# Four stacked graph layers on one core: the hardware loops of every engine written out unit by unit

## The chip, the cores and the metric

The kernel runs on one core of a Trainium2 chip. The metric is device time in microseconds (us) of one execution, lower is better. The core has TensorE (PE), VectorE (DVE), ScalarE (ACT), GpSimd (POOL) and SyncE (SP); each runs its own program in order and waits on semaphores for the others. SP issues nearly all DMA transfers. In the rows a name with a q at the end (DVEq, SPq) is the engine's sequencer, which executes register, branch and semaphore instructions and hands the rest to the engine.

## What is computed

32 graphs of 256 nodes with 256 features go through four residual layers. Cut to its core:

```python
x = layernorm(x + L0(x, adj))   # projection, masked softmax attention, elu
x = layernorm(x + L1(x, adj))   # 3 x: attention, layernorm, 256->1024->256 feed-forward with gelu, layernorm
x = layernorm(x + L2(x, adj))   # masked softmax attention, average
x = layernorm(x + L3(x, adj))   # projection, attention cut to its 16 largest weights per row, elu
```

Attention scores are a source term plus a target term with a leaky relu, masked by the adjacency matrix. All of it is float32; the feed-forward products are built from split operands (a high and a low part), three matmuls for one.

## The kernel before

**Blocks and units.** The layers are six blocks: block 0 (L0), blocks 1 to 3 (the three layers of L1, in the code the FFN blocks), block 4 (L2) and block 5 (L3). A unit is one pair of graphs (512 rows) in one block, so there are 6 x 16 = 96 units. Units are software-pipelined: step k works on unit k's output side (residual, layer norm, feed-forward), on the attention of unit k+1 and on the scores of unit k+2, and each engine's part of it is a function called step.

**How the steps are driven.** Each of the five programs is made by `drive(eng, step)`. Steps -2 and -1 and the first two steps of each block (four in block 0) and its last four are written straight out, with k a Python number. The steps between them run in a hardware loop (`eng.Fori`, line 278), whose body holds two steps, since buffers alternate with the unit's parity. Block 0's loop covers steps 4 to 11 of the block, four passes; the other blocks' loops cover steps 2 to 11, five passes. So 58 of the 96 units go through a loop: 8 in block 0 and 10 in each other block. 29 loop passes run on each engine.

**What k decides.** In a loop k is a register expression. A wait such as `dve.wait_ge(exps_done, g + 1)` then needs a register instruction that computes the value, and a DMA of unit k needs one for its address. Where k is a number both are constants. Helpers such as `known` and `by_rows` test `isinstance(k, int)`; the loops keep clear of every step where the answers would differ from those of the block's middle.

**Names that the steps below use.** On DVE: `weights` (lines 879 to 889, ends in a RECIPROCAL that occurs once per unit, in step k for unit k+1), `scores` (823 to 857), `residual` (957 or 970), `layer_norm` (746 to 754), `keep_inverse` (926, the first instruction of a step in blocks 0, 4 and 5), `row_sums` (872). On PE: `mix` (1202, weights times values, once per unit), `hidden` (1151 to 1153) and `down` (1166 to 1169, the feed-forward). On SP: `load_front` and `load_x` (line 357), `load_adj` (347), `store` (391).

Of the kernel before, what the change touches and what calls it, by code (L numbers as in the profile page):

```python
# [13 lines left out]
PAIRS = GRAPHS // 2  # L14
# [5 lines left out]
BLOCKS = 6  # L20
UNITS = BLOCKS * PAIRS
# [18 lines left out]
def graph_stack(nc, x, adj, w0, a0_src, a0_dst, attn_w, attn_b, w1, b1, w2, b2, g1, beta1, g2, beta2,  # L40
# [7 lines left out]
    with ctx:  # L48
# [214 lines left out]
        def drive(eng, step):  # L263


            def of(g):
                return int(g // PAIRS) if 0 <= g < UNITS else None

            def straight(k):
                step(k, k % 2, of(k - 1), of(k), of(k + 1), of(k + 2))  # L270

            for k in (-2, -1):
                straight(k)
            for b in range(BLOCKS):
                first = 4 if b == 0 else 2
                for p in range(first):
                    straight(b * PAIRS + p)
                with eng.Fori(first // 2, PAIRS // 2 - 2) as half:
                    for par in range(2):
                        step(half * 2 + (b * PAIRS + par), par, b, b, b, b)  # L280
                for p in range(PAIRS - 4, PAIRS):
                    straight(b * PAIRS + p)

        def k_is(k, n):
            return isinstance(k, int) and k == n
# [7 lines left out]
        def _(sp):  # L293
# [108 lines left out]
            def step(k, par, prev, cur, mid, front):  # L402
# [66 lines left out]
                if next_layer:  # L469
                    sp.wait_ge(chunk_split, 4 * cur + 2)  # L470
                    load_quarter(cur, 2, values, 0)

            drive(sp, step)
            ld.__exit__(None, None, None)
            sp.wait_ge(out_saved, 16 * PAIRS)
# [4 lines left out]
        def _(pool):  # L480
# [22 lines left out]
            def step(k, par, prev, cur, mid, front):  # L503
# [28 lines left out]
                if prev == FFN[-1]:  # L532
                    add_outer(k - 1, 1 - par)

            drive(pool, step)


        @block.scalar
        def _(act_e):
# [72 lines left out]
            def step(k, par, prev, cur, mid, front):  # L612
# [78 lines left out]
                if mid in FFN:  # L691
                    exps_steep(k + 2)
                    exps_flat(k + 2, front)

            drive(act_e, step)


# [694 lines left out]
```

## Time and profile before

| what | value |
|---|---|
| median of 3 runs | 2127.99 us (2125.98 to 2131.23) |
| the profiled execution | 2130.57 us, span 2129.0 us |
| PE busy | 1932.9 us, 91% |
| DVE busy | 1803.3 us, 85% |
| ACT busy | 1441.2 us, 68% |
| mean granted TensorE clock | 0.951 of full speed |

The span is the time from the first to the last instruction of the profiled execution; the rest of its 2130.57 us, 1.6 us, lies around it. The unit's length at a place is read as the time between the same instruction of two neighbouring units: the RECIPROCAL on DVE or the first mix matmul on PE. Blocks start, by the RECIPROCAL of their unit 0, near 25, 242, 695, 1153, 1631 and 1851 us.

### The profile page before, as it was taken

What the parts mean: (1) busy time and instruction counts of PE and PEld (TensorE: products, weight loads), DVE (VectorE), ACT (ScalarE), POOL (GpSimd) and SP (SyncE); (2) the same over time, 40 slices, a digit from 0 to 9 for tenths busy, and PEclk for the clock granted to TensorE, in tenths of its full rate; (3) what the DMA queues carried; (4) which work ended last, traced back from release to release, by engine and by line L of the source; (5) the groups of instructions that cost most, each with busy time, mean ns of one, the idle gap of its engine ahead of it and who ended that gap; (6) DMA issues with size and microseconds to landing.
All of it is one profiled execution on the core that took longest, in us unless ns stands there. A gap on an engine that the chain in (4) does not pass through costs nothing.

```text
span 2129.0 us, 40058 instructions
## 1 busy us (share of the span) xinstructions
PE 1932.9 (91%) x11697; PEld 1730.3 (81%) x11697; DVE 1803.3 (85%) x6335; ACT 1441.2 (68%) x2760; POOL 227.7 (11%) x200
## 2 busy tenths in 40 slices
PE   5999699999999999999999999999999677787774
PEld 5888589999999889999999888888888566676663
DVE  4778878888999898989888999999997567789997
ACT  3777566776766677676667677777776366666665
POOL 1111101011000001001100011111111100000000
PEclk8889899999999999999999999999999699989997
DMA  5566511111111211111111222222222345533332
GB/s 176 188 208 207 200 43 62 48 64 64 64 65 58 92 58 65 64 64 60 56 65 60 94 73 77 81 54 84 84 75 63 126 192 205 203 117 131 118 128 79
DMA packets 103033, 213.78 MB, mean 100 GB/s; under 512 B 7906, under 2 KB 65296, under 8 KB 102928
## 3 DMA queue, kind: packets, MB, share of 16 engines
q1 hardware_dynamic: 100624, 204.13, 25.9%
q0 software_dynamic: 2304, 8.39, 2.6%
q8 instruction: 48, 0.79, 0.1%
q14 instruction: 57, 0.47, 0.1%
HBM read 52.06 MB, written 16.78 MB: 32 GB/s over the span
## 4 chain that ended last, share of the span: by engine, by line
PE 61%; DVE 25%; issue 5%; ACT 3%; DMA 3%; SPq 1%; DVEq 1%; POOLq 0%; POOL 0%; ACTq 0%
PE bank L1202 10%; PE bank L1151 8%; PE bank L1153 7%; PE bank L1152 7%; PE bank L1166 6%; PE bank L1169 6%; PE bank L1168 6%; DVE stats L746 3%; PE bank L1178 3%; DVE masked L843 2%; PE bank L1264 2%; PE bank L1233 2%; DVE y L970 2%; DVE attn L883 2%; PE bank L1248 2%
## 5 line engine op out<-in xcount | busy, mean ns | idle before, releaser
L1166 PE MATMUL bank<-w_hi,act_hi 128*128 128x256 f32 x1536 | 450.6, 293 | 1.4 <-DVE act_lo L993 1.4
L1169 PE MATMUL bank<-w_hi,act_lo 128*128 128x256 f32 x1536 | 433.7, 282 | 0.0
L1168 PE MATMUL bank<-w_lo,act_hi 128*128 128x256 f32 x1536 | 432.6, 282 | 0.0
L549 ACT ACTIVATE act<-bank,vec 128x512 f32<-128x512 f32 x384 | 264.8, 690 | 234.1 <-PE bank L1153 216.4
L491 POOL TENSOR_TENSOR rstd<-var_eps,neg_half 128x4 f32<-128x4 f32 x160 | 193.3, 1208 | 1662.0 <-DVE var_eps L754 1662.0
L1151 PE MATMUL bank<-h_hi,w_hi 128*128 128x512 f32 x768 | 312.4, 407 | 17.8 <-DVE h_lo L984 10.9
L993 DVE TENSOR_TENSOR act_lo<-act,act_hi 128x512 fp32r<-128x512 f32 x384 | 257.0, 689 | 71.7 <-ACT act_hi L550 64.1
L1153 PE MATMUL bank<-h_hi,w_lo 128*128 128x512 f32 x768 | 305.4, 398 | 0.0
L1152 PE MATMUL bank<-h_lo,w_hi 128*128 128x512 f32 x768 | 305.1, 397 | 0.0
L1166 PEld LDWEIGHTS bank<-w_hi,act_hi 128*128 128x128 f32 x1536 | 290.0, 189 | 7.8 <-DVE act_lo L993 2.2
L1168 PEld LDWEIGHTS bank<-w_lo,act_hi 128*128 128x128 f32 x1536 | 289.9, 189 | 5.5
L1169 PEld LDWEIGHTS bank<-w_hi,act_lo 128*128 128x128 f32 x1536 | 289.5, 188 | 0.0
L550 ACT ACTIVATE act_hi<-bank,vec 128x512 fp32r<-128x512 f32 x384 | 264.8, 690 | 0.0
L559 ACT ACTIVATE attn<-masked,exp_bias 128x256 f32<-128x256 f32 x384 | 163.6, 499 | 61.3 <-DVE exp_bias L857 61.2
L1202 PE MATMUL bank<-values,attnT 128*128 128x256 f32 x736 | 177.6, 397 | 24.3 <-issue 10.2
L1202 PE MATMUL bank<-x_mix,attnT 128*128 128x256 f32 x800 | 185.5, 386 | 10.7 <-DMA x_mix<-state 10.4
L1151 PEld LDWEIGHTS bank<-h_hi,w_hi 128*128 128x128 f32 x768 | 145.9, 190 | 52.9 <-issue 16.6
L746 DVE BATCH_NORM_STATS2 stats<-y 128x6 f32<-128x256 f32 x512 | 179.8, 413 | 3.8 <-DMA y<-x_outer 0.5
L1202 PEld LDWEIGHTS bank<-values,attnT 128*128 128x128 f32 x736 | 142.6, 199 | 49.5 <-issue 23.3
L1202 PEld LDWEIGHTS bank<-x_mix,attnT 128*128 128x128 f32 x800 | 151.6, 194 | 31.2 <-DMA x_mix<-state 11.2
L1153 PEld LDWEIGHTS bank<-h_hi,w_lo 128*128 128x128 f32 x768 | 146.0, 190 | 34.3
L1152 PEld LDWEIGHTS bank<-h_lo,w_hi 128*128 128x128 f32 x768 | 146.6, 191 | 27.5
(101 smaller groups left out, 3412.4 us busy)
## 6 DMA issues: line engine op xcount, KB each, us to landing
x_front<-state SPq DMA_DIRECT2D x80, 512.0 KB, 3.3
x_mix<-state SPq DMA_DIRECT2D x80, 512.0 KB, 2.9
state<-y SPq DMA_DIRECT2D x56, 512.0 KB, 2.9
act<-in_adj_dram SPq DMA_DIRECT2D x32, 512.0 KB, 4.8
state<-elu_r SPq DMA_DIRECT2D x24, 512.0 KB, 2.9
x_front<-in_x_dram SPq DMA_DIRECT2D x16, 512.0 KB, 4.7
x_mix<-in_x_dram SPq DMA_DIRECT2D x16, 512.0 KB, 5.5
x_outer<-y SPq DMA_DIRECT2D x16, 512.0 KB, 4.3
```

The lines of the kernel that those rows point to most:

```text
L491: pool.tensor_tensor(rstd[i][:, :], var_eps[i][:, :], neg_half[:, :], ALU.pow).then_inc(rstd_ready[i], 1)
L549: act_e.activation(act[:, ft % 2, :], HID[ft % 4][:, :], ACT.Gelu, bias=vec[:, c:c + 1])
L550: act_e.activation(act_hi[:, ft % 4, :], HID[ft % 4][:, :], ACT.Gelu, bias=vec[:, c:c + 1])\
L746: last = dve.bn_stats(stats[i][:, t, :], buf[:, t, :])
L993: dve.tensor_tensor(act_lo[:, ft % 4, :], act[:, ft % 2, :], act_hi[:, ft % 4, :].bitcast(F32), ALU.subtract).then_inc(act_split, 1)
L1151: pe.matmul(o, w1_hi[:, c, col], h_hi[:, c, :], start=(c == 0), stop=False)
L1152: pe.matmul(o, w1_hi[:, c, col], h_lo[:, c, :], start=False, stop=False)
L1153: last = pe.matmul(o, w1_lo[:, c, col], h_hi[:, c, :], start=False, stop=(c == KT - 1))
L1166: pe.matmul(o, act_hi[:, ft % 4, col], w2_hi[:, ft, :], start=(ft == 0 and t % 2 == 0), stop=False, skip_group_check=True)
L1168: pe.matmul(o, act_hi[:, ft % 4, col], w2_lo[:, ft, :], start=False, stop=False, skip_group_check=True)
L1169: last = pe.matmul(o, act_lo[:, ft % 4, col], w2_hi[:, ft, :], start=False, stop=(ft == FT - 1), skip_group_check=True)
L1202: last = pe.matmul(banks(cur, mid)[0][u][:, i * D:(i + 1) * D], attnT[:, u, j, i * P:(i + 1) * P], v[:, u * KT + j, :], start=(j == 0), st ...
```

## The change

`drive` calls step once for every k from -2 to 95 with k a number; the loops of all five engines are gone, and with them the register instructions and the branches. No other function is touched; line numbers behind it fall by 9.

```diff
             def straight(k):
                 step(k, k % 2, of(k - 1), of(k), of(k + 1), of(k + 2))
 
-            for k in (-2, -1):
+            for k in range(-2, UNITS):
                 straight(k)
-            for b in range(BLOCKS):
-                first = 4 if b == 0 else 2
-                for p in range(first):
-                    straight(b * PAIRS + p)
-                with eng.Fori(first // 2, PAIRS // 2 - 2) as half:
-                    for par in range(2):
-                        step(half * 2 + (b * PAIRS + par), par, b, b, b, b)
-                for p in range(PAIRS - 4, PAIRS):
-                    straight(b * PAIRS + p)
```

DVE at the turn of block 5's loop, before: the end of one pass (layer norm of y), the branch, and what follows in program order, which is the first straight step and is built like the head of the loop.

```order
L746 BN_STATS stats<-y 128x6 x3
L751 BN_AGGR mean_var<-stats 128x2 [waits stats_done0]
L751 BN_AGGR mean_var<-stats 128x2 x3
L754 TENSOR_SCALAR var_eps<-mean_var 128x4 [waits moments0]
L278 REGISTER_ALU
L278 COMPARE_AND_BRANCH
L926 COPY inv_late<-inv_sum 128x4 [waits elu_exp,inv_ready]
L883 SCALAR_TENSOR_TENSOR attn,row_sum<-attn,masked 128x256 [waits inv_ready,exps_done]
```

The same place between any two steps of block 5 after the change:

```order
L737 BN_STATS stats<-y 128x6 x3
L742 BN_AGGR mean_var<-stats 128x2 [waits stats_done0]
L742 BN_AGGR mean_var<-stats 128x2 x3
L745 TENSOR_SCALAR var_eps<-mean_var 128x4 [waits moments0]
L917 COPY inv_late<-inv_sum 128x4 [waits elu_exp,inv_ready]
L874 SCALAR_TENSOR_TENSOR attn,row_sum<-attn,masked 128x256 [waits inv_ready,exps_done]
```

The two loop instructions are gone and nothing else moved.

SP in block 0's loop, before: stores of unit k (state, x_outer), then the loads of x and of the adjacency matrix for later units; an ISA row here is a register or wait instruction of its own.

```order
L391 ISA [waits normed0]
L391 DMA state<-y 128x1024
L393 DMA x_outer<-y 128x1024
L366 ISA
L357 ISA [waits x_turned]
L357 DMA x_front<-in_x_dram 128x4x256
L347 DMA act<-in_adj_dram 128x4x256 [waits mask_made]
L435 ISA [waits loops_made]
L435 DMA edges<-loop_mask 128x1024
L357 ISA [waits elu_sum]
```

After the change:

```order
L382 DMA state<-y 128x1024 [waits normed0]
L384 DMA x_outer<-y 128x1024
L348 DMA x_front<-in_x_dram 128x4x256 [waits x_turned]
L338 DMA act<-in_adj_dram 128x4x256 [waits mask_made]
L426 DMA edges<-loop_mask 128x1024 [waits loops_made]
L348 DMA x_mix<-in_x_dram 128x4x256 [waits elu_sum]
```

The transfers keep their order; the register instructions ahead of them are gone.

## Rows read from the trace of the kernel before

**Rows 1.** The page: queues that fetch instructions (packets, MB, share); the chain by engine.

```profile
q8 instruction: 48, 0.79, 0.1%
q14 instruction: 57, 0.47, 0.1%
...
PE 61%; DVE 25%; issue 5%; ACT 3%; DMA 3%; SPq 1%; DVEq 1%; POOLq 0%; POOL 0%; ACTq 0%
```

**Rows 2.** Windows inside the loops of blocks 1, 3, 5: from:to, length, busy by engine.

```profile
370.00:604.00 234.00, 234.00 (x1500) 212.81 (x1500) 210.44 (x695) 164.11 (x288) 22.51 (x17) 1.00 0.16 63
1297.00:1532.00 235.00, 230.06 (x1443) 205.84 (x1442) 217.88 (x745) 177.28 (x313) 36.69 (x32) 1.00 0.26 76
1929.00:2061.00 132.00, 103.10 (x543) 88.74 (x541) 120.68 (x453) 90.42 (x207) 8.92 (x8) 0.90 0.36 127
```

**Rows 3.** Timeline of PE, block 1: start, length; mix of three units, two apart.

```profile
533.83 1.03 PE L1202 MATMUL bank<-x_mix,attnT 128*128 128x256 f32 x4
...
590.28 1.03 PE L1202 MATMUL bank<-x_mix,attnT 128*128 128x256 f32 x4
...
646.73 1.03 PE L1202 MATMUL bank<-x_mix,attnT 128*128 128x256 f32 x4
```

**Rows 4.** DMA queues from 610 to 840 us: packets, MB, share.

```profile
q8 instruction: 12, 0.20, 0.4%
q14 instruction: 11, 0.09, 0.1%
```

**Rows 5.** Timeline of DVE, block 5: RECIPROCAL of its units 3, 13 and 15.

```profile
1903.48 0.18 DVE L889 RECIPROCAL inv_sum<-row_sum 128x4 f32<-128x4 f32 x1
...
2069.19 0.18 DVE L889 RECIPROCAL inv_sum<-row_sum 128x4 f32<-128x4 f32 x1
...
2101.45 0.18 DVE L889 RECIPROCAL inv_sum<-row_sum 128x4 f32<-128x4 f32 x1
```

**Rows 6.** Timeline of DVE, block 5: mid-pass turn of step, then a loop branch.

```profile
1951.40 0.17 DVE L754 TENSOR_SCALAR var_eps<-mean_var 128x4 f32<-128x4 f32 x1
1951.48 0.17 DVE L926 COPY inv_late<-inv_sum 128x4 f32<-128x4 f32 x1
...
1967.66 0.17 DVE L754 TENSOR_SCALAR var_eps<-mean_var 128x4 f32<-128x4 f32 x1
1968.27 0.17 DVE L926 COPY inv_late<-inv_sum 128x4 f32<-128x4 f32 x1 [0.43 <-issue]
```

**Rows 7.** Timeline of DVE, block 4: scores to residual, in the loop, then straight.

```profile
1766.82 0.15 DVE L857 SCALAR_TENSOR_TENSOR exp_bias<-s_col,m_col 128x4 f32<-128x4 f32 x1
1767.13 1.27 DVE L970 SCALAR_TENSOR_TENSOR y<-bank,inv_late,x_mix 128x256 f32<-128x256 f32 x3 [0.16 <-issue]
...
1831.65 0.15 DVE L857 SCALAR_TENSOR_TENSOR exp_bias<-s_col,m_col 128x4 f32<-128x4 f32 x1
1831.76 0.48 DVE L970 SCALAR_TENSOR_TENSOR y<-bank,inv_late,x_mix 128x256 f32<-128x256 f32 x1
```

**Rows 8.** Timeline of DVE, block 0: RECIPROCAL of its units 5, 13 and 15.

```profile
101.05 0.18 DVE L889 RECIPROCAL inv_sum<-row_sum 128x4 f32<-128x4 f32 x1
...
205.47 0.18 DVE L889 RECIPROCAL inv_sum<-row_sum 128x4 f32<-128x4 f32 x1 [0.15 <-DVE attn L883]
...
230.59 0.18 DVE L889 RECIPROCAL inv_sum<-row_sum 128x4 f32<-128x4 f32 x1 [0.15 <-DVE attn L883]
```

**Rows 9.** Timeline of DVE, block 3: RECIPROCAL of its units 5, 13 and 15.

```profile
1304.20 0.18 DVE L889 RECIPROCAL inv_sum<-row_sum 128x4 f32<-128x4 f32 x1 [0.16 <-DVE attn L883]
...
1539.13 0.18 DVE L889 RECIPROCAL inv_sum<-row_sum 128x4 f32<-128x4 f32 x1 [0.16 <-DVE attn L883]
...
1597.62 0.18 DVE L889 RECIPROCAL inv_sum<-row_sum 128x4 f32<-128x4 f32 x1 [0.16 <-DVE attn L883]
```

**Rows 10.** Timeline of DVE, block 3, straight step: second half of row_sums begins.

```profile
1548.43 0.42 DVE L872 CUSTOM_DVE_ANT_0 masked<-x_front,a_rows 128x256 f32<-128x256 f32 x1 [0.58 <-DVE s_sum L872]
```

**Rows 11.** Waits: the same idle over all units; us in total, times, longest.

```profile
DVE masked L872 <- DVE s_sum L872: 9.2, 46, 0.6
```

## The prediction

> **What bounds the kernel now.** I read the chain that ended last first, by engine [rows 1]: PE carries 61% of it, DVE 25%, and 5% is issue, time in which an engine waited for nothing that the profile shows. Register work lies in that share, so the whole span could not lose much more than 5%, about 106 us, by this change, and only where the waiting engine is the one on the path. So the question goes block by block. The windows inside the loops [rows 2] tell which engine that is. In the loop of block 1 PE is busy 234.00 of 234.00 us: PE is the bound and has no gap. In block 3, PE has 230.06 of 235.00 and DVE 217.88: nearly PE bound, with about 1 us per unit in which PE waits for the others. In block 5, DVE is busy 120.68 of 132.00 us and PE only 103.10: DVE is the bound.
>
> What makes this case readable is that the kernel before already holds the changed form. 38 of its 96 units run through straight steps, that is, with constants and no branch, beside 58 in loops. A unit's length in either form, in the same block, is the forecast of the change there. So I compare distances between the same instruction of neighbouring units.
>
> **The change part by part.** It takes away three things in the 58 loop steps: the register instructions, the 29 loop branches per engine, and the separate waits on a register. It adds one: instructions that a loop reused must now be fetched.
>
> *Blocks 1 and 2 (20 units).* Two units in the loop take 590.28 - 533.83 = 56.45 us, the two after it, mostly straight, 646.73 - 590.28 = 56.45 us [rows 3]. The register work of PE hides under its queued matmuls, that of the others under PE. Gain 0. The cover is PE's full business [rows 2]; if it were gone, the rate of block 5 below would be paid, at most 0.5 us a unit, 10 us. I take 0, since the two forms agree to 0.01 us.
>
> *Block 3 (10 units).* Loop: (1539.13 - 1304.20) / 8 = 29.37 us a unit. Straight: (1597.62 - 1539.13) / 2 = 29.25 us [rows 9]. The difference, 0.12 us a unit, gives 1.2 us. Bounds: PE's 28.23 us a unit of block 1 [rows 3] is the floor, which would give 11 us, and the straight rows are hit by fetch gaps (below), so 0 is possible too. I take 1, near the row of this block.
>
> *Block 4 (10 units).* The unit is a ring: mix on PE, the scores' matmuls, DVE's scores, DVE's residual, the next mix. Between the last instruction of the scores and the residual the loop spends 1767.13 - 1766.82 = 0.31 us and the straight step 1831.76 - 1831.65 = 0.11 us [rows 7]: four register or wait instructions stand there in the loop. That is on the ring, so 0.20 us a unit, 2.0 us. Other parts of the ring may take some of it back; between 0 and 2.5 us, I take 1.7.
>
> *Block 5 (10 units).* DVE bound, so each gap of DVE's sequencer counts. At a turn inside a pass the copy of line 926 starts 0.08 us after line 754's instruction, and across the loop branch 1968.27 - 1967.66 = 0.61 us [rows 6]: 0.53 us per branch. The rest is register instructions in DVE's own waits. In sum: the ten units of the loop take 2069.19 - 1903.48 = 165.71 us, 16.57 each; the two straight ones 2101.45 - 2069.19 = 32.26 us, 16.13 each [rows 5]. Ten times 0.44 is 4.4 us, of which five branches are 2.65. PE, ACT and the DMAs do not stand in the way, since the straight units ran at that speed with the same transfers. Bounds: the branches alone, less fetch gaps, 1.5, and the ten units 5.5 if no fetch gap is met.
>
> The price of a branch is where a page says otherwise: the Trainium skill, Advanced Engine Details and Errata, section Control Flow Timing, gives about 108 ns for a compare-and-branch. The trace does not agree, with 0.43 us of idle DVE at one loop branch [rows 6]. By the page's figure, an estimate, the five branches of block 5 would be worth 0.5 us in place of 2.65.
>
> *Block 0 (8 units).* A ring through DVE, PE, SP's queue and the load of the adjacency matrix. Loop: (205.47 - 101.05) / 8 = 13.05 us. Straight: (230.59 - 205.47) / 2 = 12.56 us [rows 8]. 0.49 times 8 is 3.9 us. In it are half a branch a unit on DVE, 0.26 us at the price of [rows 6], and SP's register instructions ahead of the loads, which delay the transfer that DVE waits for. Here DMA and PE's lower clock scatter the units, so the bounds are wide: 0 to 8 us. I take 3.9.
>
> *Entries.* The first pass is entered by a branch of its own. In blocks 0 and 5, where DVE is on the path, I give it 0.25 us each, half a loop branch: 0.5 us, between 0 and 1.
>
> *Fetch of instructions.* Now q8 brings 48 packets and q14 57 [rows 1]. In the 230 us from 610 to 840, all but the last part of it straight, they bring 12 and 11 [rows 4], which at 28.23 us a unit is 1.5 and 1.4 a unit. PE's straight units of [rows 3] lie at its beginning and did not slow down. For the 30 FFN loop units that makes some 44 and 40 new packets; the 28 other units have shorter programs and add at most as many per unit. In bytes it is nothing. The cost is the moment at which an engine crosses into new code: in a straight step of block 3 DVE stood 0.58 us [rows 10] where the same wait takes 9.2 / 46 = 0.20 us on average [rows 11]. So a crossing can cost 0.4 us where it is exposed. The straight units of [rows 5, 8, 9] already contain their crossings, so I do not subtract them again.
>
> *Sum.* 0 + 1.2 + 1.7 + 4.4 + 3.9 + 0.5 = 11.7 us. Against the profiled execution of 2130.6 us this is 2118.9 us. That execution was 2.6 us above the median of the three runs, 2127.99 us, so the median after the change comes out near 2116 us, 0.55% less.
>
> **The rivals.**
>
> *A, code fetch becomes the bound (slower).* Loops ran from code that was already there; written out, each engine crosses into new code all the time. With q14's rate as a ceiling, 1.4 x 58 is some 80 new crossings of DVE, ACT, SP and POOL together, each 0.4 us if exposed: 32 us. It decides the sign from 11.7 / 0.4 = 29 exposed crossings on, and makes the kernel slower by over 6.4 us from 45 on. With 60 of them exposed, the time is 2116 + 24 = 2140 us. For it speaks the gap of [rows 10]; against it, that PE's units keep their 28.23 us when written out [rows 3], and that the straight units of blocks 0, 3 and 5 are shorter than the loops' although fetches run there. The Trainium skill, Runtime: NRT & Kernel Launch, section Instruction fetch mechanics, says that crossing into the next block of code is mostly hidden, which would leave the 11.7 us whole; [rows 10] shows one that was not.
>
> *B, only the branches and DVE's own gaps pay (no change).* The comparison in block 0 rests on two straight units at the block's end, where loads differ and the clock varies; in blocks 3 and 4 on 0.1 to 0.2 us a unit. If those three were nothing, 4.4 + 0.5 = 4.9 us is left: 2123 us. For it: in block 0, transfers and PE's clock set much of the unit. Against: the branch gap on DVE is on block 0's path too.
>
> *C, rings speed up more than their straight samples.* The samples lie at the ends of blocks, where buffers still hold what the loop delayed. If block 0 gains 8, block 3 4, block 4 2.5 and block 5 5.5 us, the sum is 20.5: 2107.5 us.
>
> *D, the change does nothing,* since loops and written-out code run alike: excluded in block 5 by [rows 5, 6].
>
> **How the numbers follow.** The forecast, a gain of 7 to 17 us, has a chance of 0.63; C 0.09; B 0.20; A 0.08. The time is the forecast's, 2116 us. The range reaches down to 2108, C's end, and up to 2126, which takes in B with some lost fetch gaps and leaves out A: about 0.87 by these cases, less what the median of a few runs scatters by, 2 to 3 us either way. A measurement of this kernel can tell 0.3%, 6.4 us, from no change. Faster by more than that are the forecast, C and the upper edge of B: 0.74. Within it the rest of B and the mild cases of A: 0.20. Slower 0.06.
>
> **What would show it.** Block 5's units at 16.1 to 16.2 us on DVE and the copy of line 926 (then 917) 0.08 us behind its forerunner everywhere; blocks 1 and 2 still at 28.23 us; block 3 near 29.25; block 4 at 0.11 us between the instructions of [rows 7] in every unit; block 0 near 12.6; q8 and q14 together 190 to 230 packets. The forecast is wrong if units of blocks 1 and 2 are longer than 28.23 us (A on PE), if DVE idles before instructions whose inputs were long ready in block 5 (A on DVE), or if block 0 keeps 13.05 us (B).

## The result, and the profile after

The median after the change is 2118.36 us (7 runs, 2114.45 to 2121.66) against 2127.99 us before (7 runs, 2125.98 to 2131.23). The ratio is 0.995, 95% interval 0.9938 to 0.9962: faster by 0.4 to 0.6%, clear of the 0.3% bound. The profiled execution after took 2116.32 us, its span is 2113.9 us.

The page of the kernel after, queues that fetch instructions (packets, MB, share), against [rows 1]: 195 packets in place of 105.

```profile
q8 instruction: 93, 1.52, 0.3%
q14 instruction: 102, 0.84, 0.1%
```

The windows after, in the same three blocks (from:to, length, busy by engine), against [rows 2]. PE is still busy throughout in block 1. DVE's busy time in 132 us of block 5 rose from 120.68 to 123.42 us: the same work in less time. DVE still is the bound there.

```profile
370.00:604.00 234.00, 234.00 (x1504) 213.00 (x1503) 211.42 (x689) 165.27 (x292) 21.23 (x17) 1.00 0.16 62
1297.00:1532.00 235.00, 229.13 (x1444) 206.22 (x1443) 218.03 (x747) 179.18 (x316) 35.32 (x32) 1.00 0.27 77
1915.00:2047.00 132.00, 102.42 (x555) 88.38 (x554) 123.42 (x466) 92.57 (x212) 9.27 (x8) 0.92 0.35 128
```

The timeline of PE after in block 1 (start, length), answering to [rows 3]: 56.45 us per two units, twice, to the hundredth what it was.

```profile
532.11 0.38 PE L1193 MATMUL bank<-x_mix,attnT 128*128 128x256 f32 x1
...
588.56 0.38 PE L1193 MATMUL bank<-x_mix,attnT 128*128 128x256 f32 x1
...
645.01 0.38 PE L1193 MATMUL bank<-x_mix,attnT 128*128 128x256 f32 x1
```

The timeline of DVE after in block 5, RECIPROCAL of its units 3, 13 and 15, answering to [rows 5]. The ten units take 160.85 us in place of 165.71, the last two 32.04 in place of 32.26.

```profile
1893.84 0.18 DVE L880 RECIPROCAL inv_sum<-row_sum 128x4 f32<-128x4 f32 x1
...
2054.69 0.18 DVE L880 RECIPROCAL inv_sum<-row_sum 128x4 f32<-128x4 f32 x1
...
2086.73 0.18 DVE L880 RECIPROCAL inv_sum<-row_sum 128x4 f32<-128x4 f32 x1
```

The turns between two steps there, answering to [rows 6]: 0.08 us at both. Where a loop branch stood, 0.61 us have become 0.08.

```profile
1956.84 0.17 DVE L745 TENSOR_SCALAR var_eps<-mean_var 128x4 f32<-128x4 f32 x1
1956.92 0.17 DVE L917 COPY inv_late<-inv_sum 128x4 f32<-128x4 f32 x1
...
1972.87 0.17 DVE L745 TENSOR_SCALAR var_eps<-mean_var 128x4 f32<-128x4 f32 x1
1972.95 0.17 DVE L917 COPY inv_late<-inv_sum 128x4 f32<-128x4 f32 x1
```

Scores to residual in block 4 after, answering to [rows 7]: 0.11 us in the middle of the block, where the loop took 0.31.

```profile
1762.56 0.15 DVE L848 SCALAR_TENSOR_TENSOR exp_bias<-s_col,m_col 128x4 f32<-128x4 f32 x1
1762.67 1.66 DVE L961 SCALAR_TENSOR_TENSOR y<-bank,inv_late,x_mix 128x256 f32<-128x256 f32 x4
```

Both kernels were profiled a second time, later. Block by block, measured from the RECIPROCAL of a block's unit 0 to that of the next block's (block 5: to the end of the span), in us:

| block | before, two profiles | after, two profiles | change of the means |
|---|---|---|---|
| 0 | 217.7, 216.5 | 215.4, 217.5 | -0.6 |
| 1 | 452.4, 451.2 | 452.5, 450.6 | -0.2 |
| 2 | 458.0, 459.1 | 458.7, 459.1 | +0.3 |
| 3 | 478.6, 478.0 | 476.6, 476.5 | -1.7 |
| 4 | 219.5, 218.0 | 213.6, 213.1 | -5.4 |
| 5 | 278.1, 277.9 | 272.0, 272.0 | -6.0 |

The gain lies in blocks 4 and 5, with a little in block 3. Block 0 differs as much between two executions of one kernel as between the kernels. The changes add up to 13.6 us, more than the 9.6 us between the medians: both profiled executions of the kernel after lie 2 to 3 us below its median, and the runs of one kernel spread over 5 to 7 us. The table tells where the gain lies, the medians how large it is.

### The profile page after: what moved, and what is told of

Read it like the earlier page. It is cut to its first block and busy times, and to the rows that moved or that the text cites. A ratio compares the mean times of both kernels' runs of the same rounds, so it can differ in the third digit from the quotient of the medians.

```text
span 2113.9 us, 37216 instructions
## 1 busy us (share of the span) xinstructions
PE 1926.1 (91%) x11697; PEld 1727.4 (82%) x11697; DVE 1800.2 (85%) x6335; ACT 1441.1 (68%) x2760; POOL 224.6 (11%) x200
## 5 line engine op out<-in xcount | busy, mean ns | idle before, releaser
L1157 PE MATMUL bank<-w_hi,act_hi 128*128 128x256 f32 x1536 | 450.6, 293 | 1.3 <-DVE act_lo L984 1.3
L1193 PE MATMUL bank<-x_mix,attnT 128*128 128x256 f32 x800 | 186.9, 388 | 10.4 <-DMA x_mix<-state 10.1
```

Of the source, the lines that this page charges most:

```text
L1157: pe.matmul(o, act_hi[:, ft % 4, col], w2_hi[:, ft, :], start=(ft == 0 and t % 2 == 0), stop=False, skip_group_check=True)
L1193: last = pe.matmul(banks(cur, mid)[0][u][:, i * D:(i + 1) * D], attnT[:, u, j, i * P:(i + 1) * P], v[:, u * KT + j, :], start=(j == 0), st ...
```

## Experiments

**Which engine's program matters.** `drive` got a flag, and the two kernels differ only in who passes it.

```diff
-        def drive(eng, step):
+        def drive(eng, step, out=False):
...
             for b in range(BLOCKS):
+                if out:
+                    for p in range(PAIRS):
+                        straight(b * PAIRS + p)
+                    continue
...
-            drive(dve, step)
+            drive(dve, step, out=True)
```

> Only VectorE's program is written out; the four other engines keep their loops. Theory (the gain lies where DVE's own sequencer is on the path): block 5's units at 16.0 us as in the changed kernel, so about 6 us gained there, 1 to 2 in block 3, 2 in block 4 (the 0.2 us a unit between scores and residual), 1 to 2 in block 0: 9 to 11 us of the 12 to 15 of the full change, time 2117 to 2120. Rival (the gain is spread over all sequencers, SP's above all): under 6 us, over 2122.

Measured: 2116.16 us median, ratio to before 0.9944 (0.9927 to 0.996), 12.5 us less than the 2128.69 us of the kernel before in the same series. The theory held, and more, since the time is just under its range: within the spread of the runs, DVE alone brings all of the gain. The timeline of DVE in block 5, units 3 and 13: 160.81 us for ten units, as in the changed kernel.

```profile
1894.08 0.18 DVE L893 RECIPROCAL inv_sum<-row_sum 128x4 f32<-128x4 f32 x1
...
2054.89 0.18 DVE L893 RECIPROCAL inv_sum<-row_sum 128x4 f32<-128x4 f32 x1
```

The complement passes the flag for SP, POOL, ACT and PE, and leaves DVE its loops.

> All engines written out but VectorE, which keeps its loops. Theory (DVE decides): block 5 keeps 16.6 us a unit, blocks 1 and 2 28.23; only block 0 (SP's register instructions ahead of its loads) and perhaps 0.05 us a unit in block 4 gain: 0 to 4 us in all, 2124 to 2128. Rival (spread over all sequencers): 6 us or more, under 2122. Rival A (code fetch costs): slower than before, since most of the new code is here.

Measured: 2127.53 us, ratio 0.9995 (0.9985 to 1.0005): no gain that the times can tell. Its block 5 (timeline of DVE, units 3 and 13) takes 165.77 us for ten units, as before the change.

```profile
1906.98 0.18 DVE L893 RECIPROCAL inv_sum<-row_sum 128x4 f32<-128x4 f32 x1
...
2072.75 0.18 DVE L893 RECIPROCAL inv_sum<-row_sum 128x4 f32<-128x4 f32 x1
```

Together the two settle where the gain in blocks 4 and 5 comes from, and so nearly all of it: from DVE's program, whatever the other four do. They also answer rival A for PE: here PE fetched its 93 packets as in the changed kernel, its units in blocks 1 and 2 kept 28.23 us, and no time was lost. One detail stands apart: block 3's units were shortened by either edit, 29.27 us with DVE written out and 29.21 us with the others written out, against 29.37 before. That its about 1 us of waiting per unit is shared between engines would explain it, but no run here shows it. So the other four may hold 1 to 2 us in block 3. The total of the second kernel doesn't show them, and its block table can't settle it, since the profiled execution was the slowest of its ten (2134.08 us, with block 0 at 221.8 us).

**Which blocks.** The flag of the first kernel is heeded only outside the FFN blocks.

```diff
-                if out:
+                if out and b not in FFN:
```

> Only VectorE's program is written out, and only in blocks 0, 4 and 5; blocks 1 to 3 keep its loops. Theory (DVE's sequencer counts where DVE or a ring through it sets the unit): block 4 near 213 us and block 5 near 272 as in the changed kernel, block 3 at 29.37 us a unit as before, blocks 1 and 2 at 28.23: 2117 to 2120. Rival (block 3 holds a real share): over 2121.

Measured: 2120.08 us (one run; before on the same chip 2128.70), at the upper end of the theory's range; block 4 213.9 us, block 5 273.5 us, block 3 at 29.42 us a unit. The 28 units written out in the other blocks bring 8.6 us in this one run. That the loops of the FFN blocks hold the rest, some 2 us, fits block 3, which took 479.5 us here and 476.6 after the change; a single run can't resolve it.

**An entry, and the jump back.** The steps have constants, as in the changed kernel, but every former pass stands in a loop of one pass.

```diff
-                with eng.Fori(first // 2, PAIRS // 2 - 2) as half:
-                    for par in range(2):
-                        step(half * 2 + (b * PAIRS + par), par, b, b, b, b)
+                for p in range(first, PAIRS - 4, 2):
+                    with eng.Fori(0, 1):
+                        straight(b * PAIRS + p)
+                        straight(b * PAIRS + p + 1)
```

> Constants as in the changed kernel, but the two steps of each former loop pass stand in a loop of one pass: 29 loop entries per engine, no jump back, no register in a step. Theory (an entry costs DVE about 0.2 us, the jump back 0.5): DVE loses 4 x 0.2 in block 0 and 5 x 0.2 in block 5, blocks 1 and 2 stay at 28.23; 1 to 3 us over the changed kernel, 2119 to 2122. Rival (any branch costs 0.5 on the path): 4 to 5 us over it. Rival (only register instructions cost): no difference to it, 2118.

Measured: 2119.24 us, ratio to before 0.9954 (0.994 to 0.9968), 0.9 us over the changed kernel's median, which the scatter of the runs (some 3 us each way) does not resolve. The timeline of DVE does: units 3 to 13 of block 5 take 162.07 us, 1.2 us more than in the changed kernel. In this stretch five one-pass loops end and four begin, so an end and the entry behind it cost about 0.24 us together. Two neighbouring units there, 16.03 and 16.26 us, give 0.23. That is near the 0.25 us that the prediction gave an entry, and half the price of a jump back.

```profile
1895.84 0.18 DVE L890 RECIPROCAL inv_sum<-row_sum 128x4 f32<-128x4 f32 x1
...
2057.91 0.18 DVE L890 RECIPROCAL inv_sum<-row_sum 128x4 f32<-128x4 f32 x1
```

A fourth kernel was to keep the register instructions and drop only the jump back, by one-pass loops whose steps still take the loop's register.

```diff
+                for q in range(first // 2, PAIRS // 2 - 2):
+                    with eng.Fori(q, q + 1) as half:
+                        for par in range(2):
+                            step(half * 2 + (b * PAIRS + par), par, b, b, b, b)
```

> Every former loop pass stands in a loop of one pass that still computes its values in registers: no jump back, but all register instructions and 29 entries. Against the kernel before this takes away the jumps back alone. Theory (in block 5 a jump back costs DVE 0.5, an entry 0.2, registers 0.15 a unit): block 5's ten units at 16.40 us, between the 16.57 before and the 16.21 of the one-pass loops with constants; block 4 stays at 10.5 or above, since its ring waits on registers, not on the jump: 2123 to 2126. Rival (branches alone cost): 16.21 and 10.29, under 2121.

Measured: 2118.78 us, 16.21 us a unit in block 5, 10.29 in block 4, exactly the rival's numbers. But it decides nothing. In a loop of one pass the register's value is known when the program is built, and all waits had become constants: DVE executes 58 register instructions and 29 branches, two and one per loop, against 980 and 29 in the kernel before, and every kind of instruction occurs as often as in the one-pass loops with constants. So this is a second run of that kernel, and the share of registers alone was not isolated by an experiment. The trace of before gives an estimate: in block 5, units without a jump back take 16.37 us and those with one 16.86 us, against 16.02 us for most units after the change, so some 0.35 us a unit for registers and their waits and 0.49 us for a jump.

**Longer passes.** Loops as before, with four steps per pass.

```diff
-                first = 4 if b == 0 else 2
-                for p in range(first):
+                for p in range(4):
                     straight(b * PAIRS + p)
-                with eng.Fori(first // 2, PAIRS // 2 - 2) as half:
-                    for par in range(2):
-                        step(half * 2 + (b * PAIRS + par), par, b, b, b, b)
+                with eng.Fori(1, PAIRS // 4 - 1) as part:
+                    for q in range(4):
+                        step(part * 4 + (b * PAIRS + q), q % 2, b, b, b, b)
```

> Loops as before, but each pass holds four steps in place of two (every block: 4 steps straight, 8 in two passes, 4 straight). Jumps back fall from 23 to 6 per engine, and the body of DVE in blocks 1 to 3 doubles. Theory (0.5 us per jump back on DVE, the rest registers): block 5 gains 3 x 0.5 plus 2 x 0.17 = 1.9 us and blocks 1 and 2 stay at 28.23 us: 2124 to 2127. Rival (code that doesn't stay in the engine has to be fetched anew at the jump back): DVE stands 1 us or more after the jump back in blocks 1 to 3, with fetch packets all through the loop.

Measured: 2124.05 us (one run). The time is just where the theory put it, and its reasons are wrong for block 5, which gained nothing (277.8 us against 278.1 and 277.9). The rival is what happened, only in block 5 rather than in blocks 1 to 3. At the one jump back there DVE stood for 3.10 us (timeline of DVE):

```profile
1992.44 0.17 DVE L753 TENSOR_SCALAR var_eps<-mean_var 128x4 f32<-128x4 f32 x1
1995.71 0.17 DVE L925 COPY inv_late<-inv_sum 128x4 f32<-128x4 f32 x1 [3.10 <-issue]
```

and the DMA queues from 1980 to 2000 us carry code:

```profile
q14 instruction: 3, 0.02, 0.4%
q8 instruction: 1, 0.02, 0.3%
```

One of these q14 packets starts at 1993.54 us, while DVE stands. In the kernel before, the same jump cost 0.43 us of idle [rows 6], and its trace has no packet of code at all from 1935 to 2060 us. The length of the body decides, not the number of steps. From jump to jump DVE executes 163 instructions in block 5 before and 319 here; in block 4 the pass of four steps has only 221, its jump cost 0.38 us of idle, and no code was fetched behind it (timeline of DVE, this run):

```profile
1766.32 0.17 DVE L753 TENSOR_SCALAR var_eps<-mean_var 128x4 f32<-128x4 f32 x1
1766.87 0.17 DVE L925 COPY inv_late<-inv_sum 128x4 f32<-128x4 f32 x1 [0.38 <-issue]
```

So in block 5 the code at the head of the longer body was no longer at hand and had to be fetched while DVE stood. The Trainium skill, Runtime: NRT & Kernel Launch, section Instruction fetch mechanics, says that a taken branch to code outside the small window the engine holds makes it wait for a fetch. The trace agrees, with 3.10 us, and adds that the body of 163 instructions did not meet it. In blocks 1 and 2 PE's work covered it: block 1's units next to its jump take 29.15 and 27.39 us on DVE, 28.27 on average. The rest of the gain came from blocks 4 (216.1 us) and 0 (215.3 us), the latter within its scatter.

**More of the same kind.** DVE increments a semaphore named taken in six places, and nobody waits on it. Each increment makes an instruction of its own between a wait and the work behind it.

```diff
                 last.then_inc(stats_done[i], 1)
                 dve.wait_ge(stats_done[i], n + 1)
-                dve.sem_inc(taken, 1)
                 for t in range(T):
                     last = dve.bn_aggr(mean_var[i][:, t, :], stats[i][:, t, :])
```

> The changed kernel less DVE's increments of the semaphore named taken, on which nobody waits; each stands as an instruction of its own between a wait and the work that follows (six places in the code). Theory (DVE's sequencer instructions on the path cost 0.1 us each): block 5 has about five a unit on its path, 0.4 us of 16.0, block 3 and block 0 two to four: 10 to 16 us in all, 2103 to 2109. Rival (they hide under the engine's queue): 0 to 3 us, 2115 to 2118.

Measured: 2102.26 us, ratio to before 0.9878 (0.9861 to 0.9894), 16 us less than the changed kernel and just under the theory's range. This version beats both. Block by block, in one profile each, it gains 8.1 us over the changed kernel in block 5, 4.1 in block 3 and 2.5 in block 4. The ten units of block 5 take 2041.67 - 1885.66 = 156.01 us, 0.48 us a unit less; the timeline of DVE:

```profile
1885.66 0.18 DVE L877 RECIPROCAL inv_sum<-row_sum 128x4 f32<-128x4 f32 x1
...
2041.67 0.18 DVE L877 RECIPROCAL inv_sum<-row_sum 128x4 f32<-128x4 f32 x1
```

One place of it, the end of the statistics to the moments. In the changed kernel the statistics end at 1954.88 + 1.41 = 1956.29 and the moments start at 1956.43, 0.14 us later:

```profile
1954.88 1.41 DVE L737 BATCH_NORM_STATS2 stats<-y 128x6 f32<-128x256 f32 x4
...
1956.43 0.38 DVE L742 BATCH_NORM_AGGREGATE mean_var<-stats 128x2 f32<-128x6 f32 x4
```

In the lean one 0.03 us later, so 0.11 us for one increment. At some 0.1 us each, the five in a unit of block 5 make up its 0.48 us:

```profile
1960.23 1.41 DVE L737 BATCH_NORM_STATS2 stats<-y 128x6 f32<-128x256 f32 x4
1961.67 0.38 DVE L741 BATCH_NORM_AGGREGATE mean_var<-stats 128x2 f32<-128x6 f32 x4
```

The same with the other four engines still in loops:

> Only VectorE written out, the others in loops, and DVE's increments of taken left out. Theory: the same as with all engines written out, 2103 to 2109, since only DVE's program matters. Rival (once DVE is faster, the other engines' registers and jumps come onto the path): 3 us or more above that one.

Measured: 2102.01 us, ratio 0.9876 (0.986 to 0.9893), the same as with all written out. Even with the kernel 26 us faster than before, the loops of the others cost nothing that the times can tell. The original loops on DVE with the increments left out have no measurement, so whether the two gains add up is not shown.

**A second profile of each.** Both kernels unchanged; the blocks are in the table above.

> The kernel before, profiled once more. Theory (block 4's half-clock window in its middle belongs to the looped form): one unit of about 12.1 us among units of 10.5 in block 4 again, and the block near 219.5 us. Rival (chance of that one execution): no such unit, 217 us or less. Block 0 between 214 and 221 would show that its 2.3 us of gain are within its scatter.

Measured: 2126.59 us. Block 4 took 218.0 us with a unit of 12.13 us in its middle, and another of 12.26 near its end (timeline of DVE in that run):

```profile
1748.18 0.18 DVE L889 RECIPROCAL inv_sum<-row_sum 128x4 f32<-128x4 f32 x1 [0.16 <-DVE attn L883]
1760.31 0.18 DVE L889 RECIPROCAL inv_sum<-row_sum 128x4 f32<-128x4 f32 x1 [0.16 <-DVE attn L883]
1770.95 0.18 DVE L889 RECIPROCAL inv_sum<-row_sum 128x4 f32<-128x4 f32 x1 [0.16 <-DVE attn L883]
```

> The changed kernel, profiled once more. Theory: block 4 near 213.6 us with all middle units at 10.29, block 5 near 272, blocks 1 and 2 at 28.23 a unit, block 3 near 476.6; block 0 anywhere from 213 to 221. Rival (chance): block 4 with a unit of 12 us.

Measured: 2115.15 us, block 4 213.1 us, its middle units all 10.29 us:

```profile
1747.57 0.18 DVE L880 RECIPROCAL inv_sum<-row_sum 128x4 f32<-128x4 f32 x1
1757.86 0.18 DVE L880 RECIPROCAL inv_sum<-row_sum 128x4 f32<-128x4 f32 x1
1768.15 0.18 DVE L880 RECIPROCAL inv_sum<-row_sum 128x4 f32<-128x4 f32 x1
```

What such a long unit is, the windows show. The first row is the kernel before from 1763 to 1785, with the long unit of its first profile, the second the one behind it, the third the kernel after; the column behind the busy times is the granted clock of TensorE.

```profile
1763.00:1785.00 22.00, 16.86 (x99) 14.47 (x99) 15.27 (x73) 14.62 (x32) 2.01 (x2) 0.92 0.51 203
1785.00:1807.00 22.00, 16.86 (x115) 15.01 (x114) 15.99 (x80) 15.20 (x33) 2.01 (x2) 1.00 0.50 203
...
1760.00:1782.00 22.00, 17.20 (x116) 15.14 (x114) 16.20 (x81) 16.12 (x36) 2.02 (x2) 1.00 0.53 210
```

For some 3.4 us the clock was at the lower of its two levels, 1.2 GHz, and a mix took 5.38 us in place of 3.7 (timeline of PE before):

```profile
1768.90 5.38 PE L1202 MATMUL bank<-values,attnT 128*128 128x256 f32 x16 [1.51 <-issue]
...
1781.09 3.72 PE L1202 MATMUL bank<-values,attnT 128*128 128x256 f32 x16 [1.46 <-DVE y L970]
```

After the change the clock holds its upper level, 2.4 GHz, through the middle and the end of the block, as the window from 1716 to 1844 us shows:

```profile
1716.00:1844.00 128.00, 101.65 (x665) 90.14 (x664) 95.19 (x471) 90.80 (x196) 12.19 (x12) 1.00 0.55 216
```

All four profiles in which DVE ran loops in block 4 (before twice, the complement, the longer passes) have such a unit in its middle; the eight in which DVE's steps there had constants (after twice, DVE alone, blocks 0, 4 and 5 alone, the one-pass loops twice, and both without the increments) have none. That it goes with the form of DVE's steps is shown. PE had shorter gaps in the written-out form, busy 17.20 of 22 us against 16.86; that these are why the clock stayed up is argued only.

## Why the prediction was right

It said 2116 us, range 2108 to 2126; 2118.36 us came. The sum was 11.7 us; the medians differ by 9.6 us, the first pair of spans by 15.1 and the second by 11.7. The method held, to read the changed form's unit from the straight steps that the kernel before already has, and so did the cause, DVE's own program. Its terms fared unequally.

- **Blocks 1 and 2, 0 us: right**, 56.45 us per two units in all forms. **Block 3, 1.2 us: right** in its size: the units of [rows 9] went from 29.37 to 29.25 us, and the whole block lost 1.7 us.
- **Block 5, 4.4 us: right, a little small, and split wrongly.** The ten units lost 4.86 us. The straight units taken as the sample, 16.13 us, included one that crossed into new code (16.21 us); most units after the change take 16.02 us. The rest of the block's 6.0 us is the entry (0.5 foreseen for both blocks that have one on DVE's path) and the straight units around it. The prediction counted five branches, 2.65 us. Five passes have four jumps back, and the fifth branch falls through, with 0.09 us of idle. At 0.49 us these four make 2.0 us, and registers and their waits, at 0.35 us a unit, make 3.5: the larger part, not the smaller. Together they are 5.5 us, of which the gaps at new code took 0.6 back.
- **The price of a branch.** The 0.43 us that the prediction set against a figure for one instruction is a whole turn of the loop. DVE's branch instructions themselves last 0.050 to 0.072 us in the trace of before. At the turn of [rows 6], 0.26 us pass behind the branch until the sequencer's next instruction, and two register instructions follow. So the row says nothing against a price for the branch alone; a whole turn costs about 0.5 us.
- **Block 4, 1.7 us: too small by three times.** It lost 5.4 us. The 0.20 us a unit between scores and residual is gone as foreseen, and a unit is 0.26 us shorter, 10.29 for 10.55 us, 2.6 us in ten. The other half was missed: one or two units of the looped form ran into the lower clock, about 1.7 us each. The granted clock in the loop of block 4 was there to be read in the trace before and was passed over. The step that failed is the range of this term, "between 0 and 2.5 us". The window of that loop before has 0.98 where the other form has 1.00:

```profile
1727.00:1813.00 86.00, 65.43 (x417) 57.49 (x416) 62.49 (x305) 59.32 (x129) 8.05 (x8) 0.98 0.52 207
```

- **Block 0, 3.9 us: wrong.** The means of two profiles each differ by 0.6 us. The failing step is the sample: 12.56 us came from the block's last two straight units, of which one already loads a mask of 128 KB in place of an adjacency block of 512 KB. Its interval is 12.10 us, the other's 13.01. The loop's eight units ([rows 8]) took 13.05 and 12.95 us in the two profiles before, 12.70 and 12.98 after. The jump on DVE is gone there too, three gaps of together 1.3 us, but DVE's wait for the adjacency block grew: over these eight units from 9.0 and 7.0 us in the two profiles before to 10.1 and 13.2 after. The unit waits for that transfer, and gave the gain back. Rival B had named this weakness.
- **The total** came out right by two errors that cancel, which is luck: 1.7 and 3.9 us were forecast for blocks 4 and 0, and 5.4 and 0.6 came.
- **Code fetch.** 195 packets, in the 190 to 230 foreseen. Rival A is out as the bound: with all other engines written out, the time did not move. Its mechanism is there, at a small price. In block 5 after the change DVE idles in three places for nothing that the profile shows, before its instructions 7232, 7359 and 7487, counted in order from the start of the trace with the sequencer's own: 127 and 128 apart. A q14 packet has 8192 bytes, 64 for each of 128 instructions. The units concerned are 0.31, 0.37 and 0.23 us longer; at six other multiples of 128 in the block no time is lost. The gap of [rows 10] and one of 0.07 us in the straight sample of block 5 (at 2093.48 us) are 1280 instructions of DVE's program apart, ten times 128, with each loop's body counted once, so the prediction was right to read them as crossings. Two of the three (timeline of DVE after):

```profile
1878.23 0.43 DVE L887 MAX8 top_a<-attn 128x8 f32<-128x256 f32 x1 [0.23 <-issue]
...
1908.62 0.17 DVE L917 COPY inv_late<-inv_sum 128x4 f32<-128x4 f32 x1 [0.28 <-issue]
```

- **Not foreseen:** that the edits of four of the five engines were idle, but for 1 to 2 us in block 3 at most. The prediction gave SP's register instructions a part in block 0; with SP and three others written out and DVE not, no gain shows there, with 13.28 us a unit in that profile.

## What to carry to other kernels

Read a loop's price on the engine that sets the pace, in its own sequencer: there a jump back was 0.5 us, four register instructions between two of its operations 0.2 us, and an increment standing alone 0.11 us, and on the four other engines together all of it cost less than the times can tell. Where straight and looped copies of the same step stand in one trace, compare them, but only steps with the same transfers. Read the granted clock of each stretch beside them. And once registers and jumps are gone, look at what else stands alone between a wait and its work: the increments that nobody read were worth more, 16 us, than the loops.

## What the runs showed of the hardware

- A loop's jump back cost DVE 0.43 us of idle with a body of 163 DVE instructions and 3.10 us with one of 319, when the head of the loop had to be fetched again; a body of 221 cost 0.38 us. The end of a one-pass loop and the entry into the next cost 0.24 us together.
- Fetching code all the time, 195 packets in 2114 us, cost PE nothing measurable. DVE's gaps at new code lie 128 instructions apart; in block 5 the units with three of these places were 0.23 to 0.37 us longer, and the six other places cost nothing.
- In block 4 the TensorE clock stayed at its upper level in all eight profiles with constants in DVE's steps, whose units were 0.26 us shorter; in the looped form it fell to 1.2 GHz for some 3.4 us in the middle of the block in each of four profiles.
